# Rope attention in a four-layer transformer kernel: rotating q and k with tokens on partitions, turning the heads on the matrix engine, and scores from row tiles of 32 rows

### What is the reference?

```python
# x (8,128,256), ctx (8,128,128), pos (8,128,2) for both sides; 32 heads of 8
q = (x @ Wq).reshape(b, n, 32, 8)
k, v = jnp.split(ctx @ Wkv, 2, axis=-1)          # each reshaped to (b, n, 32, 8)
# apply_axial_rope: per position axis, pairs of neighbouring features are turned
ang = pos[..., :, None] * freqs
out = jnp.stack([x1 * cos - x2 * sin, x1 * sin + x2 * cos], axis=-1)
logits = jnp.einsum('bqhd,bkhd->bhqk', q, k) / sqrt(8)
w = jax.nn.softmax(logits, axis=-1)
attn = jnp.einsum('bhqk,bkhd->bqhd', w, v).reshape(b, n, 256)
return attn @ Wout + bout
```

### What was edited?

The projections put tokens on partitions (128 tokens x 512 columns, both the plain and the swapped features), and the rotation is one VectorE multiply by a small table and one GpSimd add. The high and low parts are written into padded slots of 32 columns per head (`tm_k`, `tm_q`), and TensorE transposes turn them so that each head has 32 partitions of its own: 24 rows of parts and one row for the maximum. Scores and transposed scores are matmuls of 24 and 25 rows on row tiles of 32 rows, with no mask. K is prepared for all batches ahead of the attention, q one batch at a time within it, as is the output projection, one pair of batches at a time. `turned`, its transfers and `k_msk` are gone. The layernorm's scaling moves from VectorE to ScalarE, attn's high part from ScalarE to VectorE, and the split of the rope weights into the FFN before. The input transfers are reordered and cut, and the angle tables have 128 elements in place of 2,048 per partition.

```diff
-        turned = nc.dram_tensor("turned", [8, P, 2, H], F32, kind="Internal").ap()
...
-        q_aug = r(8 * T).rearrange("p (g t) -> p g t", g=8)
-        k_msk = r(4 * 1024).rearrange("p (n g j t) -> p n g j t", n=4, g=2, j=4)
+        K_rows = r(8 * T).rearrange("p (g t) -> p g t", g=8)
+        Q_rows = r(2 * 8 * S).rearrange("p (n g t) -> p n g t", n=2, g=8)
+        Q_aug = r(2 * 4 * S).rearrange("p (n g t) -> p n g t", n=2, g=4)
...
+        def slots(tm):
+
+            return tm.rearrange("p g (j s d) -> p (g j) s d", j=4, d=HD)
+
+        def heads(v):
+            return v.rearrange("p (h d) -> p h d", d=HD)
...
-
-                def write(t):
-                    low, n = low_parts(t)
-                    sp.wait_ge(low, 4 * a + n)
-                    sp.dma_start(turned[t], f32(rot[:, t % 4])).then_inc(rp_wr[t % 2], 16)
-
-                def read(t):
-                    side, u, m = rot_place(t)
-                    dst, arrived, parts = (K_all, k_in, (0, 0, 1)) if side == "k" else (f32(q_aug), q_in, (0, 1, 0))
-                    sp.wait_ge(rp_wr[t % 2], 16 * (4 * a + t // 2 + 1))
-                    for s, part in enumerate(parts):
-                        sp.dma_start(dst[32 * s:32 * s + 32, GL * m:GL * m + GL, half(u)],
-                                     turned[t, :, part, :].rearrange("(g r) t -> r g t", g=GL)
-                                     ).then_inc(arrived[u], 16)
-
-                write(0)
-                for t in range(1, 8):
-                    write(t)
-                    read(t - 1)
-                read(7)
+                sp.dma_start(rw_raw[:, 0:3 * D], rope_w[a][:, 0:3 * D]).then_inc(rw_in[0], 16)
+                if p == 0:
+                    for u in range(2):
+                        sp.dma_start(X[:, :, half(u)], x_t.rearrange("(k p) t -> p k t", p=P)[:, :, half(u)]
+                                     ).then_inc(s_x[u], 16)
...
+                def rest_k(k):
+                    t, x, tm = 8 * a + k, rot_k[:, k % 4], slots(tm_k[:, k % 2])
+                    pool.wait_ge(kp_mul, t + 1)
+                    pool.tensor_tensor(x[:, 0], x[:, 0], x[:, 1], ALU.add).then_inc(kp_add, 1)
+                    pool.wait_ge(kp_hi, t + 1)
+                    pool.tensor_tensor(tm[:, :, 1, :], heads(x[:, 0]), f32(tm[:, :, 0, :]),
+                                       ALU.subtract).then_inc(kp_lo, 1)
+
+                def rest_q(b):
+                    t, x, tm = 8 * a + b, rot_q[:, b % 2], slots(tm_q[:, b % 2])
+                    pool.wait_ge(qp_mul, t + 1)
+                    pool.tensor_tensor(x[:, 0], x[:, 0], x[:, 1], ALU.add).then_inc(qp_add, 1)
+                    pool.wait_ge(qp_add, t + 1)
+                    if b >= 2:
+                        pool.wait_ge(mt_mm, 16 * a + 2 * (b - 1))
+                    pool.tensor_copy(tm[:, :, 0:2, :], heads(x[:, 0]).unsqueeze(2).to_broadcast([P, HEADS, 2, HD])
+                                     ).then_inc(qp_hi, 1)
+                    pool.wait_ge(qp_hi, t + 1)
+                    pool.tensor_tensor(tm[:, :, 2, :], heads(x[:, 0]), f32(tm[:, :, 0, :]),
+                                       ALU.subtract).then_inc(qp_lo, 1)
+
...
-                def masked(w):
-                    b, c, v = unit(w)
-                    if w % UNITS in (0, UNITS // 2):
-                        pool.wait_ge(k_in[b // 4], 96 * (a + 1))
-                    if w % UNITS >= 4:
-                        pool.wait_ge(st_mm, 2 * (w - 4) + 2)
-                    shape = [96, 2, 4, S]
-                    pool.tensor_tensor(k_msk[0:96, w % 4],
-                                       K_all[0:96, GL * c + 2 * v:GL * c + 2 * v + 2, b * S:b * S + S]
-                                       .unsqueeze(2).to_broadcast(shape),
-                                       col[0:96, 2:6].unsqueeze(1).unsqueeze(3).to_broadcast(shape),
...
+                def hi_k(k):
+                    act.wait_ge(kp_add, 8 * a + k + 1)
+                    if k >= 2:
+                        act.wait_ge(kp_T, 2 * (8 * a + k - 1))
+                    act.activation(slots(tm_k[:, k % 2])[:, :, 0:3:2, :],
+                                   heads(rot_k[:, k % 4, 0]).unsqueeze(2).to_broadcast([P, HEADS, 2, HD]),
+                                   ACT.Copy).then_inc(kp_hi, 1)
+
+                def rows_k(k):
+                    act.wait_ge(kp_T, 2 * (8 * a + k) + 1)
+                    act.activation(K_rows[:, 0:4, toks(k)], PS[:, 2, :].rearrange("p (g t) -> p g t", g=4),
+                                   ACT.Copy).then_inc(kp_ev[0], 1)
+
+                def rows_q(b, h):
+                    act.wait_ge(qp_T, 2 * (8 * a + b) + h + 1)
+                    if b >= 2:
+                        act.wait_ge(lg_mm, w0 + 4 * (b - 1))
+                    act.activation(Q_rows[:, b % 2, 4 * h:4 * h + 4, :],
+                                   PS[:, 7 if b else 4, :].rearrange("p (g t) -> p g t", g=4),
+                                   ACT.Copy).then_inc(qp_ev, 1)
...
+                def max_rows(n):
+                    act.wait_ge(mt_mm, n + 1)
+                    if n - n0 >= 2:
+                        act.wait_ge(st_mm, 2 * (n - 1))
+                    act.activation(Q_aug[:, n % 2], PS[:, 6, :].rearrange("p (g t) -> p g t", g=4),
                                    ACT.Copy).then_inc(mt_ok, 1)
 
...
+                def probs(w):
+                    act.wait_ge(st_mm, w + 1)
+                    wait_from_1(act, at_av, w - 1)
+                    act.activation(pT[:, w % 2].rearrange("p (x h) t -> p x (h t)", x=2), PS[:, 2:4, :],
                                    ACT.Exp, scale=HD ** -0.5).then_inc(at_exp, 1)
 
...
                         w2_split(c, c % 2, 0, c < 2)
+                    next_rope_hi(p)
...
+                def project_k(k):
+                    if k >= 2:
+                        pe.wait_ge(kp_mul, 8 * a + k - 1)
+                    product(pe, PS[:, k % 2, :], [(ctx_hi[:, toks(k)], ctx_lo[:, toks(k)], *w(0, 2 * D))]
+                            ).then_inc(kp_mm, 1)
+
+                def turn_k(k):
+                    pe.wait_ge(kp_lo, 8 * a + k + 1)
+                    for h in range(2):
+                        if k >= 1:
+                            pe.wait_ge(kp_ev[h], 8 * a + k)
+                        for g in range(4):
+                            tr = pe.transpose(PS[:, 2 + h, g * P:g * P + P], f32(tm_k[:, k % 2, 4 * h + g, :]),
+                                              ident[:])
+                        tr.then_inc(kp_T, 1)
+
+                def project_q(b):
+                    pe.wait_ge(h_lo, l0 + b // 2 + 1)
+                    if b == 1:
+                        pe.wait_ge(v_ev, 4 * a + 3)
+                    if b >= 2:
+                        pe.wait_ge(qp_ev, 2 * (8 * a + b))
+                    product(pe, PS[:, 7 if b else 4, :], [(h_hi_t[:, k, toks(b)], h_lo_t[:, k, toks(b)],
+                                                           *w(3 * D + 2 * D * k, 2 * D)) for k in range(KC)]
+                            ).then_inc(qp_mm, 1)
+
+                def turn_q(b, h):
+                    if h == 0:
+                        pe.wait_ge(qp_lo, 8 * a + b + 1)
+                        if b == 4:
+                            pe.wait_ge(pair_out, 2 * a + 1)
+                        if b == 6:
+                            pe.wait_ge(x_out, 2 * p + 1)
+                    else:
+                        pe.wait_ge(qp_ev, 2 * (8 * a + b) + 1)
+                    for g in range(4):
+                        tr = pe.transpose(PS[:, 7 if b else 4, g * P:g * P + P], f32(tm_q[:, b % 2, 4 * h + g, :]),
+                                          ident[:])
+                    tr.then_inc(qp_T, 1)
...
                 def score(w_):
                     b, c, v = unit(w_)
-                    pe.wait_ge(km, w_ + 1)
+                    if v == 0:
+                        pe.wait_ge(qp_ev, 2 * (8 * a + b) + c + 1)
                     wait_from_1(pe, at_mx, w_)
-                    for g in range(2):
-                        mm = pe.matmul(PS[:, g, :], q_aug[0:96, GL * c + 2 * v + g, b * S:b * S + S],
-                                       k_msk[0:96, w_ % 4, g].rearrange("p j t -> p (j t)"), start=True, stop=True)
+                    for g in range(GL):
+                        for x in range(2):
+                            rows = slice(32 * (2 * v + x), 32 * (2 * v + x) + 24)
+                            mm = pe.matmul(PS[:, x, g * S:g * S + S], Q_rows[rows, b % 2, GL * c + g, :],
+                                           K_rows[rows, GL * c + g, toks(b)], start=True, stop=True)
                     mm.then_inc(lg_mm, 1)
 
-                def max_turn(w_):
-                    pe.wait_ge(at_mx, w_ + 1)
-                    wait_from_1(pe, mt_ok, w_)
-                    for g in range(2):
-                        tr = pe.transpose(PS[0:4, 7, g * P:g * P + P], row_max[:, w_ % 2, 4 * g:4 * g + 4], ident[:])
```

(300 more changed lines are left out.)

449 lines of the change are left out of this document (172 added, 277 removed).

### Where does the old version spend its time?

How to read it: one execution, slowest core, us unless ns; L and a number is a source line. 1 busy time by engine, 2 the same in 40 slices (tenths; PEclk the granted TensorE clock), 3 DMA queues, 4 the chain that set the end, 5 groups by cost and what they waited for, 6 DMA issues and landing times.

```text
span 1357.8 us, 18858 instructions
## 1 busy us (share of the span) xinstructions
PE 1153.1 (85%) x6868; PEld 907.7 (67%) x6868; DVE 749.7 (55%) x1214; ACT 550.7 (41%) x985; POOL 656.9 (48%) x451
## 2 busy tenths in 40 slices
PE   2699979999678998854676779979869997999997
PEld 2567757777467887743554657758657775877876
DVE  6546552333348878888998636543554655333333
ACT  4256543333244344322223246633425754333332
POOL 0557313666324454324775467512165732566664
PEclk8879989999879999976886869989987998999999
DMA  2640013433201101000000460011073001333332
GB/s 104 193 118 1 2 47 91 109 108 108 86 20 42 52 31 42 1 35 1 1 0 0 130 180 2 2 47 51 31 208 104 2 4 44 111 108 108 108 108 74
DMA packets 40565, 88.75 MB, mean 65 GB/s; under 512 B 5904, under 2 KB 13072, under 8 KB 40112
## 3 DMA queue, kind: packets, MB, share of 16 engines
q1 hardware_dynamic: 40496, 87.82, 22.0%
HBM read 74.03 MB, written 13.76 MB: 65 GB/s over the span
## 4 chain that ended last, share of the span: by engine, by line
PE 68%; DVE 20%; ACT 3%; DMA 3%; POOL 2%; issue 2%; SPq 1%; POOLq 0%; DVEq 0%; ACTq 0%
PE PS L335 15%; PE PS L337 14%; PE PS L336 14%; PE PS L984 7%; PE PS L997 4%; PE PS L967 4%; PE PS L1188 2%; PE PS L1005 2%; DVE AF L320 2%; PE PS L975 2%; DVE AF L314 2%; DVE AF L315 2%; DVE AF L322 2%; DVE h_tok L1285 1%; DVE AR L1535 1%
## 5 line engine op out<-in xcount | busy, mean ns | idle before, releaser
L335 PE MATMUL PS<-h_hi_t,AR 128*128 128x512 f32 x624 | 260.2, 417 | 61.1 <-DVE h_lo_t L1310 21.3
L337 PE MATMUL PS<-h_hi_t,AR 128*128 128x512 f32 x624 | 255.9, 410 | 0.0
L336 PE MATMUL PS<-h_lo_t,AR 128*128 128x512 f32 x624 | 255.6, 410 | 0.0
L1520 DVE TENSOR_TENSOR AF<-AF,PS 128x512 f32<-128x512 f32 x114 | 78.2, 686 | 275.7 <-ACT AF L749 275.5
L486 POOL TENSOR_TENSOR AR<-AF,col 96x1024 fp32r<-96x1024 f32 x96 | 183.2, 1912 | 85.6 <-PE PS L984 85.6
L506 POOL TENSOR_TENSOR AR<-AF,AR 128x256 fp32r<-128x256 f32 (+1 forms) x122 | 129.7, 1065 | 196.1 <-ACT AR L738 161.7
L513 POOL TENSOR_TENSOR AF<-AF 128x512 f32<-128x512 f32 x78 | 130.0, 1667 | 135.7 <-DVE AF L1520 126.3
L749 ACT ACTIVATE AF<-PS 128x512 f32<-128x512 f32 x122 | 72.8, 597 | 286.3 <-PE PS L337 286.1
L335 PEld LDWEIGHTS PS<-h_hi_t,AR 128*128 128x128 f32 x624 | 123.6, 198 | 96.1 <-issue 31.2
L1388 DVE TENSOR_REDUCE AF<-PS 128x8 f32<-128x1024 f32 x96 | 117.6, 1225 | 124.4 <-PE PS L967 124.4
L335 PE MATMUL PS<-AR 128*128 128x512 f32 x308 | 126.3, 410 | 20.0 <-DVE AR L1535 14.4
(11 more groups left out here) (181 smaller groups left out, 1821.8 us busy)
## 6 DMA issues: line engine op xcount, KB each, us to landing
AF<-in_ffn_w SPq DMA_DIRECT2D x53, 256.0 KB, 4.1
AF<-cw_tab SPq DMA_DIRECT2D x52, 256.0 KB, 4.2
turned<-AF SPq DMA_DIRECT2D x24, 512.0 KB, 7.1
AF<-turned SPq DMA_DIRECT2D x36, 256.0 KB, 6.0
AR<-turned SPq DMA_DIRECT2D x36, 256.0 KB, 5.7
AF<-in_ffn_w SPq DMA_DIRECT2D x53, 128.0 KB, 2.0
AF<-in_gqa_w SPq DMA_DIRECT2D x8, 640.0 KB, 5.1
AF<-in_rope_w SPq DMA_DIRECT2D x3, 1152.0 KB, 5.8
```

The source lines that it names most:

```text
L335: pe.matmul(dst, wh, mh, start=start and i == 0, stop=False)
L336: pe.matmul(dst, wh, ml, start=False, stop=False)
L337: last = pe.matmul(dst, wl, mh, start=False, stop=stop and i == len(sides) - 1)
L1520: dve.tensor_tensor(dst[:, u, :], sil_t[:, u, :], PS[:, 5 + 2 * u, :], ALU.mult).then_inc(gm, 1)
```

### How fast was the old version?

| | |
|---|---|
| median of 3 launches | 1358.14 us (1357.89 to 1359.89) |
| the profiled launch | 1359.46 us, its span 1357.8 us |
| PE busy | 1153.1 us (85%) |
| DVE busy | 749.7 us (55%) |
| POOL busy | 656.9 us (48%) |
| ACT busy | 550.7 us (41%) |
| chain that ended last | PE 68%, DVE 20%, ACT 3%, DMA 3%, POOL 2% |

### Did it help?

Run time went up by 12.7%.

The kernel after takes 1531.62 us (median of four, 1527.94 to 1534.64) beside 1358.02 us for the kernel before, now the median of four launches as well: 1.127 times as long (95% interval 1.124 to 1.130), 174 us slower. The profiled launch took 1529.85 us.

What follows compares the result with a forecast made beforehand. It took latency, with two DRAM transfers on the chain, to bound each rope stage ahead of the attention, and TensorE to bound the attention. 1358 - 45 (fronts) - 15 (attentions) = 1298 us, range 1260 to 1335.

Steps and rivals of the forecast that it cites:

- The attention runs at 2.7 us per unit: Attention loop: about 2.7 us expected for each unit, beside 2.67 us before, with TensorE setting the pace.
- The two scores cost 1.1 us where they had cost 1.45: Attention, per unit: scores and transposed scores together about 1.1 us in place of 1.45, if two row groups overlap.
- Other work adds about 0.7 us per unit: Attention loop: q's projection and turning and the output projection add about 0.7 us per unit, some formerly outside the loop.
- A shorter tail and a faster start save 5 us per stage: Attention: shorter tail and faster start than the masked K allowed, 5 us off each stage, 15 in all.
- The front gets shorter by 27, 9 and 9 us: Ahead of the attention: 27 us off the first stage, 9 off each of the later two, together 45 us.
- The strongest other side: row tiles don't overlap, 1,400 us: Attention: both scores 1.9 us per unit, loop 27 us more per stage, front gains only 20; slower had chance 0.05.

Runs made afterwards that it cites:

- the stretch from 145 us: Part of a separate kernel computing none of the network: unbroken stretches of one matmul form each, every one after 90 matmuls of 128 rows by 512 columns; no total time given.

### Why was the prediction wrong: the attention was priced at full clock, and its own terms added up to more?

The prediction was 1298 us, in a range of 1260 to 1335, with a chance of 0.93 for faster. The kernel took 1531.62 us, 174 us more than before. The main cause is the clock: the new scores use 24 and 25 of TensorE's rows, its granted clock is 0.59 to 0.61 in the attention in place of 0.91, and the engine works at 1.2 GHz for most of it. The old kernel with nothing changed but its scores cut from 96 and 100 rows to 24 and 25 took 1583.84 us, 224 us more. The new kernel with two useless matmuls of 128 rows added to each of its 96 units (a unit is eight heads of one batch) took 1448.95 us, 83 us less; with the same two cut to 24 rows it took 1554.04 us.

One more row of the kernel before, the first 21 us of its first attention (PE, PEld, DVE, ACT, POOL, granted clock, DMA share, GB/s):

```profile
67.50:88.50 21.00, 19.05 (x122) 13.26 (x122) 7.23 (x8) 8.36 (x15) 8.99 (x6) 0.54 0.74 196
```

Point by point:

- **The attention runs at 2.7 us per unit.** This is the step that failed. From the first row maxima of the first attention to the last, 31 units later, 152.2 us passed, 4.9 each, where the kernel before took 86.5 us, 2.8 each. The prices of the scores had been taken from a stretch at a clock of 1.00 and carried over to matmuls of another shape. The trace of the kernel before had a warning: in the row above TensorE was busy for 19.1 of 21 us at a granted clock of 0.54, so a busy TensorE was not sure of its clock. Both kernels come into each attention at half clock, after TensorE has mostly waited (busy for 0.00 of 5.50 us before 67.5 us in the old one, for 1.93 of 6.00 us before 48 us in the new one). What differs is what follows: the old steps of 96 and 100 rows read 0.50 until 82 us and 1.00 from 88 us to the end; with the 24-row steps the clock is still 0.50 at 82 to 88 us, and after it has risen it falls back, 1.00 at 130 to 136 us and 0.50 from 142, with one wait in between, of 1.14 us.
- **The two scores cost 1.1 us where they had cost 1.45.** Right at full clock: 0.59 us each, 1.18 together. Two row groups do overlap: eight matmuls of 24 rows by 128 columns take 74 ns each there, where 240 of 128 rows by 128 columns in an unbroken stretch took 112 ns each, and with the transposed scores put on all 128 rows that step took 0.95 us in place of 0.59. But at half clock the two take 2.08 us together, more than the old ones did at full clock (1.44).
- **Other work adds about 0.7 us per unit.** At full clock q's projection takes 1.50 us and its turning 1.03 us per four units, and the output projection 1.49 us per eight: 0.38 + 0.26 + 0.19 = 0.83 us per unit. With waits, a unit needs 3.3 us at full clock against 2.59 before. The prediction's own terms, 2.67 - 1.45 + 1.1 + 0.7, come to 3.0, and it wrote down 2.7, noting only that some of this work had stood outside of the loop before. It had: q's projection stood ahead of the attention and the output projection behind its last scores, while q's turning on TensorE is new. But ahead of the attention TensorE was busy for only 32.6 of 67.5 us, while in the loop it is the engine that sets the pace, and work that moves into the loop adds to it. Over 96 units 0.6 to 0.7 us are 60 to 70 us.
- **A shorter tail and a faster start save 5 us per stage.** Wrong. From the last row maxima to the end of the attention the new kernel takes 21.1 us where the old one took 14.6, and 17.7 us in the run with full rows, where the clock is higher.
- **The front gets shorter by 27, 9 and 9 us.** Right in kind: 19.6 us ahead of the first scores (67.5 to 47.9 us), and from the end of the residual to the first scores 40.2 to 32.8 in the second stage and 42.1 to 32.8 in the third: 36 us in place of 45.
- **The strongest other side: row tiles don't overlap, 1,400 us.** It had the right engine and the wrong reason. They overlap; it was the clock. That its time lies nearer to the measured one than the forecast does is luck. Its own terms, 27 us more in each of three stages and 20 us off, come to 1,419 us.

The sum, with its split: the attentions are 209 us longer, the rest 38 us shorter, 170 us between the profiled launches. In the run with full rows the 96 added pairs took 67 us, so without them about 1,380 us are left, an estimate of the new kernel's time at nearly full clock (0.89 in the attention). So some 150 us of the loss are the clock, and some 25 us are what the longer loop costs beyond what the fronts win; this split is worked out and was not run as such.

The Trainium skill, in "TensorE: Matmul & The Clock Gate", Part 1, says that "the default state is throttled, and activity releases the throttle", and puts the gate down to how busy the engine has been. The traces here agree on the two levels, but how busy TensorE is does not decide it alone: it was busy for 10.00 of 10.00 us at 0.50 with 24 rows, and for 26.00 of 26.00 us at 1.00 with 96 or 128. The Trainium skill, in the same page's Part 3 (Packing small matmuls), has row tiles run concurrently; 74 ns beside 112 ns agree.

What stays open: whether it is the number of rows of each matmul, or how many row groups are at work at a time, that matters, and where between 25 and 96 rows the line lies. Four groups of 24 rows in turn fell to 0.50 as well, in the stretch from 145 us, so using all groups did not keep the clock. No run tried 64 rows.

### What carries over to other kernels?

Before cutting TensorE's work into row tiles of few rows, look at whether the stretch will keep its clock: a busy share near 100% says nothing of it, the granted clock in the same row does. Count on half clock where the matmuls of few rows are the bulk of the work, and leave full-row matmuls among them where a choice exists. And when work moves from a stage that waits into a loop that TensorE bounds, add it at full price.

### What did the runs show of the hardware?

- Rows, not columns or length, took the clock down: matmuls of 24 rows by 512 columns started at 1.00 with 228 ns each, fell to 0.50 and took 427 ns each there, where 96 rows by 512 columns stayed at 1.00 and took 227 ns.
- Float32 transposes of 128 x 128 held the clock at 1.00 for 25 us by themselves. The Trainium skill, in "TensorE: Matmul & The Clock Gate", Part 4 (PE-mode transpose), has it that the full clock doesn't engage for the transpose mode. Here, once it was up, they kept it. Whether they would raise it from 0.50 was not run.
- At a clock of 0.50, 24-row matmuls of 128 columns took 107 ns each, from start to start, on two row groups and 53 ns on four; at 1.00 they had taken 55 and 27 ns. Four groups at half clock thus pass 128-row matmuls at full clock (112 ns) by two to one, counted in matmuls and not in rows; the new kernel's scores use only two at a time, 130 ns each at half clock (1.04 us for eight).
- Useless work made a kernel faster: two full-row matmuls per unit, 67 us of TensorE time in that run, took 83 us off the whole.
